# Layer-norm projection and causal softmax attention: two stages, or one unrolled block with the first maxima moved between the projection's matmuls

### What is the reference?

```python
x = x + _L0_attn_ref(_layernorm(x, axis=-1), L0_attn_Wq, L0_attn_Wk, L0_attn_Wv, L0_attn_Wout)

def _L0_attn_ref(x, Wq, Wk, Wv, Wout):        # 16 heads of 16
    q = jnp.einsum('bld,dhe->blhe', x, Wq)
    k = jnp.einsum('bld,dhe->blhe', x, Wk)
    v = jnp.einsum('bld,dhe->blhe', x, Wv)
    a = jnp.einsum('bqhd,bkhd->bhqk', q, k) / Dh ** 0.5
    mask = jnp.tril(jnp.ones((1, 1, Lq, Lq), dtype=jnp.bool_))
    a = jnp.where(mask, a, NEG_INF)
    a = jax.nn.softmax(a, axis=-1)
    o = jnp.einsum('bhqk,bkhd->bqhd', a, v)
    return jnp.einsum('blhe,hed->bld', o, Wout)
```

### What does the change do?

`project` as a stage of its own is gone, with its loop and its barriers. Its work is unrolled into the block of `attend`, in one static order that `project_order` makes: the steps of a tile are the four q and k products ("q") and two halves of v ("v"), and from the third tile on each step is followed by three units of the maxima of the first four query tiles. What is left of these 160 units follows behind the projection, and `attend_order` starts with them made. x, its transposition, the parts and v have two buffers each in place of one; the products use two score banks, v a third, and the transpositions the bank of the sums. Each tile is loaded back from DRAM right behind its own stores. `pb`, `ob` and the second buffers of keys and values lie where the projection's buffers were.

```diff
-LOOP_SEMS = 54
+LOOP_SEMS = 72
-def project(nc, io, k, ps, scr):
...
+LEAD = 4
+PER_STEP = 3
+HEAD_SCALE = (DH ** -0.5, 1.0)
+def project_order():
+    maxima = [u for u in MAXIMA if u[0] < LEAD]
+    order = [("load", 0), ("load", 1), ("stats", 0), ("apply", 0), ("turn", 0, 0), ("turn", 0, 1), ("stats", 1), ("apply", 1)]
+    done = turned = 0
+    def step(*items):
+        nonlocal done, turned
+        order.extend(items)
+        if items[0][1] < 2:
+            return
+        for u in maxima[done:done + PER_STEP]:
+            order.append((DIAGONAL,) + u[:2] if u[2] == DIAGONAL else ("m",) + u)
+        done += len(maxima[done:done + PER_STEP])
+        if turned < LEAD - 1 and done >= 2 * PER_STEP + sum(u[0] <= turned for u in maxima):
+            order.append(("t", turned))
+            turned += 1
+    for i in range(NT):
+        if i + 2 < NT:
+            order.append(("load", i + 2))
+        step(("q", i, 0))
+        step(("q", i, 1), ("rest", i, 0))
+        step(("v", i, 0), ("rest", i, 1), ("store", i, 0))
+        if i + 1 < NT:
+            order.append(("turn", i + 1, 0))
+        step(("q", i, 2))
+        if i + 2 < NT:
+            order.append(("stats", i + 2))
+        if i + 1 < NT:
+            order.append(("turn", i + 1, 1))
+        step(("q", i, 3), ("rest", i, 2))
+        if i + 2 < NT:
+            order.append(("apply", i + 2))
+        step(("v", i, 1), ("rest", i, 3), ("store", i, 1))
+    for u in maxima[done:]:
+        order.append((DIAGONAL,) + u[:2] if u[2] == DIAGONAL else ("m",) + u)
+    for n in range(turned, LEAD - 1):
+        order.append(("t", n))
+    return order
...
 def attend_order():
-    at = {"s": 0, "m": 0, "a": 0, "t": 0}
+    at = {"s": 0, "m": sum(u[0] < LEAD for u in MAXIMA), "a": 0, "t": LEAD - 1}
...
 def attend(nc, io, k, ps, scr):
-    order = attend_order()
+    order = project_order() + attend_order()
...
+    VPROJ, XTURN = 2, AV
...
+        with ExitStack() as early:
+            eb = lambda n, shape, dt=F32: early.enter_context(nc.sbuf_tensor(n, shape, dt))
+            x, xn, xt = eb("x_a", [P, 2, SUB, D]), eb("xn_a", [P, SUB, D]), eb("xt_a", [P, 2, DC, T])
+            rest = eb("rest", [P, 4, T])
+            w = eb("w_qkv", [P, 3, DC, D])
+            qkp = eb("part", [P, 2, 2, 3, DC, T], BF16)
+            v = eb("v_a", [P, 2, SUB, H, 2 * DH])
+        pb = sb("pb", [P, PSLOTS, G, T])
+        kb.append(sb("kb1", [P, G, N], BF16))
+        vb.append(sb("vb1", [P, N // P, G * 2 * DH]))
...
             def _(sp):
+                    elif st[0] == "store":
+                        store_parts(n, 1)
+                        sp.wait_ge(sem["v"], 2 * n + 2)
+                        sp.dma_start(scr.v.rearrange("(i s p) n -> i p s n", s=SUB, p=P)[n],
+                                     v[:, n % 2].rearrange("p s h e -> p s (h e)")).then_inc(sem["v_out"], 16)
+                        sp.wait_ge(sem["q_out"], 48 * (n + 1))
+                        load_q(n)
+                        sp.wait_ge(sem["k_out"], 48 * (n + 1))
+                        load_k(0, n)
+                        sp.wait_ge(sem["v_out"], 16 * (n + 1))
+                        load_v(0, n)
...
             def _(pe):
+                    if st[0] == "q":
+                        i, o = st[1:]
+                        a, c = o // DC, o % DC
+                        if (i, o) == (0, 0):
+                            pe.wait_ge(wsem["in_"], 48)
+                        if o == 0:
+                            pe.wait_ge(sem["xt"], DC * (i + 1))
+                        if 4 * i + o >= 2:
+                            pe.wait_ge(sem["rest"], 4 * i + o - 1)
+                        for ic in range(DC):
+                            mm = pe.matmul(ps[:, o % 2, :], w[:, a, ic, c * P:(c + 1) * P], xt[:, i % 2, ic, :],
+                                           start=(ic == 0), stop=(ic == DC - 1))
+                        mm.then_inc(sem["qk_ps"], 1)
+                        continue
...
-def build(nc, io, out, stages=("project", "attend", "mix", "nystrom")):
+def build(nc, io, out, stages=("attend", "mix", "nystrom")):
-        if "project" in stages:
-            project(nc, io, k, ps, scr)
```

More of the change, by code:

```diff
@@ L462, in attend_order @@
     N = len(CHUNKS)
-    at = {"s": 0, "m": 0, "a": 0, "t": 0}
+    at = {"s": 0, "m": sum(u[0] < LEAD for u in MAXIMA), "a": 0, "t": LEAD - 1}
     pe = act = dve = copied = 0.0
-    exp_end, s_free, m_free, summed, max_end, rows, asked = [], [], [], [], {}, {}, {}
+    exp_end, s_free, m_free, summed, asked = [], [], [0.0] * MSLOTS, [], {}
+    max_end, rows = {LEAD - 1: 0.0}, {n: 0.0 for n in range(LEAD - 1)}
     tiled = False
@@ L544, in attend @@
             [f"rows_in{i}" for i in range(QSLOTS)] + [f"stored{i}" for i in range(OSLOTS)] + \
-            ["scores", "probs", "cut", "summed", "max_ps", "max_used", "neg_max", "turned", "out_sb", "dve", "ones", "ones_b", "mask"]
-    order = attend_order()
+            ["x_in0", "x_in1", "pool", "var", "rstd", "xn", "xt_ps", "xt", "qk_ps", "v_ps", "p1", "rest", "p2", "p3", "v", "q_out", "k_out", "v_out",
+             "scores", "probs", "cut", "summed", "max_ps", "max_used", "neg_max", "turned", "out_sb", "dve", "ones", "ones_b", "mask"]
+    order = project_order() + attend_order()
     ring = [st for st in order if st[0] in ("m", "t", DIAGONAL)]
@@ L554, in attend @@
     AV, RING = SSLOTS, SSLOTS + 1
+    VPROJ, XTURN = 2, AV
+    OTHERS = ("load", "stats", "apply", "rest", "store")
     NTL = len(ORDER)
@@ L561, in attend @@
         stored = [sem[f"stored{i}"] for i in range(OSLOTS)]
-        kb = [sb(f"kb{p}", [P, G, N], BF16) for p in range(2)]
-        vb = [sb(f"vb{p}", [P, N // P, G * 2 * DH]) for p in range(2)]
+        wsem = stage_sems(ctx, nc, "projw", ["in_", "ones"])
+        kb = [sb("kb0", [P, G, N], BF16)]
+        vb = [sb("vb0", [P, N // P, G * 2 * DH])]
         qb = sb("qb", [P, QSLOTS, G, T], BF16)
-        pb = sb("pb", [P, PSLOTS, G, T])
         mx = sb("mx", [P, 2, G, SUB, 2 + NT - 1])
@@ L570, in attend @@
         cr = sb("cr", [2 * G, 2, T], BF16)
+        st, mv, rstd = sb("st_a", [P, SUB, 6]), sb("mv_a", [P, SUB, 2]), sb("rstd_a", [P, SUB])
+        onesb = sb("onesb", [SROWS - KROWS, T], BF16)
+        with ExitStack() as early:
[8 more added lines that the diff above has]
+        vb.append(sb("vb1", [P, N // P, G * 2 * DH]))
         ob = sb("ob", [P, OSLOTS, T])
-        onesb = sb("onesb", [SROWS - KROWS, T], BF16)
         def uses(n, slots):
@@ L618, in send_rows, with store_parts @@
                         sp.dma_start(qb[KROWS:SROWS, n % QSLOTS, j], cr[2 * j:2 * j + 2, n % 2]).then_inc(rows_in[n % QSLOTS], 16)
-                def load_tile(i):
-                    load_k(0, i)
-                    load_q(i)
-                    load_v(0, i)
-                load_tile(0)
-                load_tile(1)
-                sp.wait_ge(sem["ones_b"], 1)
-                load_ones(0)
-                load_tile(2)
+                def store_parts(i, a):
+                    done = (sem["q_out"], sem["k_out"])[a]
+                    sp.wait_ge(sem["p3"], 4 * i + 2 * a + 2)
+                    for m in range(3):
+                        sp.dma_start((scr.q, scr.k)[a].rearrange("a (c p) (i n) -> i a p c n", c=DC, n=T)[i, m],
+                                     qkp[:, i % 2, a, m]).then_inc(done, 16)
@@ new lines, in load_x, with load_w @@
+                def load_x(i):
+                    if i >= 2:
+                        sp.wait_ge(sem["xn"], SUB * (i - 1))
+                        sp.wait_ge(sem[f"x_in{i % 2}"], 16 * (i // 2))
+                    sp.dma_start(x[:, i % 2], io["L0_attn_x"].rearrange("o (i s p) d -> (o i) p s d", s=SUB, p=P)[i]).then_inc(sem[f"x_in{i % 2}"], 16)
+                def load_w():
+                    for i, name in enumerate(("L0_attn_Wq", "L0_attn_Wk", "L0_attn_Wv")):
+                        sp.dma_start(w[:, i], io[name].rearrange("(c p) h e -> p c (h e)", p=P)).then_inc(wsem["in_"], 16)
@@ L630, in _ @@
                 for st in order:
                     n = st[1]
-                    if st[0] == "t":
+                    if st[0] == "load":
+                        load_x(n)
+                        if n == 0:
+                            load_w()
+                    elif st == ("store", 0, 0):
+                        store_parts(0, 0)
+                        sp.wait_ge(sem["ones_b"], 1)
+                        load_ones(0)
+                    elif st[0] == "store" and st[2] == 0:
+                        store_parts(n, 0)
+                    elif st[0] == "store":
[9 more added lines that the diff above has]
+                        load_v(0, n)
+                    elif st[0] == "t":
@@ L633, in _ @@
                         send_rows(n)
-                        if n + 3 < NT:
-                            load_tile(n + 3)
                     elif st[0] == "s" and G * CHUNK_NO[st[1:3]] + st[3] == G * LAST_CHUNK[n] + G - 1 and n + QSLOTS < NTL:
```

(95 more changed lines are left out.)

### What did one profiled run look like?

How to read it: one execution, slowest core, us unless ns; L and a number is a source line. 1 busy time by engine, 2 the same in 40 slices (tenths; PEclk the granted TensorE clock), 3 DMA queues, 4 the chain that set the end, 5 groups by cost and what they waited for, 6 DMA issues and landing times. The chain is left out here.

```text
span 2623.6 us, 38122 instructions
## 1 busy us (share of the span) xinstructions
PE 2384.7 (91%) x13660; PEld 1028.9 (39%) x13660; DVE 1901.9 (72%) x4142; ACT 1440.9 (55%) x2836; POOL 281.1 (11%) x406
## 2 busy tenths in 40 slices
PE   5758989999999999999999999995688989799898
PEld 3333323333333343333333333321344444466455
DVE  3328879999988888998988888820355555688676
ACT  1323546666777777777777777774111111477454
POOL 3220000000000001100000000001111110100353
PEclk9877989999999999999999999997699999899899
DMA  3453310000111000310000000002101010000001
GB/s 101 153 175 88 85 52 21 21 1 11 31 31 26 27 22 21 101 41 11 11 11 11 1 5 5 5 9 70 35 25 48 24 48 0 1 1 1 1 25 41
DMA packets 93676, 91.84 MB, mean 35 GB/s; under 512 B 10417, under 2 KB 80961, under 8 KB 93505
## 3 DMA queue, kind: packets, MB, share of 16 engines
q1 hardware_dynamic: 93504, 89.62, 11.5%
HBM read 55.37 MB, written 33.82 MB: 34 GB/s over the span
## 5 line engine op out<-in xcount | busy, mean ns | idle before, releaser
L740 ACT ACTIVATE pb<-ps 128x512 f32<-128x512 f32 (+3 forms) x2304 | 1088.1, 587 | 515.3 <-PE ps L709 513.3
L762 DVE TENSOR_REDUCE mx<-ps 128x1 f32<-128x512 f32 (+3 forms) x2176 | 1234.2, 636 | 153.7 <-PE ps L675 150.9
L709 PE MATMUL ps<-qb,kb 98*128 98x512 bf16 (+3 forms) x2304 | 797.1, 367 | 26.4 <-DMA qb<-cr 12.9
L675 PE MATMUL ps<-kb,qb 96*128 96x512 bf16 (+3 forms) x2176 | 743.3, 368 | 7.9 <-DVE mx L762 5.1
L724 PE MATMUL ps<-pb,vb 128*32 128x512 f32 (+2 forms) x4608 | 516.3, 566 | 0.4 <-POOL pb L792 0.4
L709 PEld LDWEIGHTS ps<-qb,kb 98*128 98x128 bf16 x2304 | 220.0, 97 | 402.2 <-ACT pb L740 231.3
L675 PEld LDWEIGHTS ps<-kb,qb 96*128 96x128 bf16 x2176 | 204.4, 98 | 353.0 <-DVE mx L762 221.9
L922 PE MATMUL ps<-w_e,xt_c 128*128 128x512 f32 x512 | 237.9, 613 | 21.9 <-ACT xt_c L1036 21.9
L792 POOL TENSOR_SCALAR_AFFINE_SELECT pb<-pb 128x512 f32<-128x512 f32 x128 | 81.2, 635 | 1537.0 <-ACT pb L740 1537.0
L724 PEld LDWEIGHTS ps<-pb,vb 128*32 128x32 f32 x4608 | 120.4, 109 | 233.6 <-issue 142.8
L922 PEld LDWEIGHTS ps<-w_e,xt_c 128*128 128x128 f32 x512 | 96.3, 195 | 136.4 <-issue 105.6
(11 more groups left out here) (257 smaller groups left out, 1879.5 us busy)
## 6 DMA issues: line engine op xcount, KB each, us to landing
kb<-k_parts SPq DMA_DIRECT2D x192, 64.0 KB, 2.8
qb<-q_parts SPq DMA_DIRECT2D x192, 64.0 KB, 2.5
v_ones<-v_a SPq DMA_DIRECT2D x8, 1024.0 KB, 7.0
vb<-v_ones SPq DMA_DIRECT2D x32, 256.0 KB, 3.5
attn_sums<-ob SPq DMA_DIRECT2D x32, 256.0 KB, 2.2
q_parts<-part SPq DMA_DIRECT2D x24, 256.0 KB, 2.5
k_parts<-part SPq DMA_DIRECT2D x24, 256.0 KB, 4.8
x_a<-in_L_attn_x SPq DMA_DIRECT2D x8, 512.0 KB, 4.7
```

The lines of the kernel that those rows point to most:

```text
L675: pe.matmul(ps[:, bank, 0:wide], qb[0:KROWS, n % QSLOTS, j, s * P:(s + 1) * P], kb[g % 2][0:KROWS, j, b * T:b * T + wide], start=True, sto ...
L709: pe.matmul(ps[:, u % SSLOTS, o:T], kb[g % 2][0:SROWS, j, c * P:(c + 1) * P], qb[0:SROWS, n % QSLOTS, j, o:T], start=True, stop=True).then ...
L740: act.activation(pb[:, q % PSLOTS, j, o:T], ps[:, u % SSLOTS, o:T], ACT.Exp).then_inc(sem["probs"], 1)
L762: dve.tensor_reduce(mx[:, n % 2, j, s, at:at + 1], ps[:, bank, 0:wide], AX, ALU.max).then_inc(sem["max_used"], 1)
```

### How fast was the old version?

| | before |
|---|---|
| median of 3 runs, us | 2632.6 (2626.24 to 2633.01) |
| the profiled execution's own time, us | 2625.34 |
| its span, us | 2623.6 |
| mean granted TensorE clock | 0.954 |
| TensorE matmul busy, us (share) | 2384.7 (91%) |
| VectorE busy, us (share) | 1901.9 (72%) |
| ScalarE busy, us (share) | 1440.9 (55%) |
| first matmul of the projection, us | 34.15 |
| first matmul of the attention's maxima, us | 199.23 |
| first scores, us | 216.51 |

### Faster or slower?

Faster: a run takes 3.2% less time than it did.

| | before | after |
|---|---|---|
| median, us | 2632.81 (4 runs) | 2548.64 (4 runs, 2540.74 to 2553.06) |
| ratio, 95% interval | 1 | 0.968 (0.9646 to 0.9714) |
| the profiled execution's own time, us | 2625.34 | 2544.62 |
| its span, us | 2623.6 | 2542.9 |
| mean granted TensorE clock | 0.954 | 0.957 |

The change is 84 us faster by the medians, 81 us by the profiled spans. The first exponential comes 7.0 us later than before, and the stretch of exponentials is 89.5 us shorter; 217.2 + 1592.0 against 224.2 + 1502.5 leaves 82.5 us at the end of the attention, which is the whole gain.

A forecast was written before the change was run, and what follows sets the result against it. Nothing was full in the projection, VectorE's row maxima held the attention's start, and TensorE bounded everything from about 400 us. Savings of 56 us by an earlier build-up and 9 us of idle TensorE made 65 us: 2568 us, range 2545 to 2600.

The forecast's parts named there:

- The main cause: Projection and attention's start: 160 row maxima move forward into VectorE's idle time, so scores start with them done, not some 25.
- Scores begin near 212 us: End of projection: two tiles at 14 us, six at 19 us to 176 us, then 52 maxima alone; before, near 217 us.
- The 52 maxima behind the projection: Between projection and scores: the maxima left over run alone at 0.69 us each, from 176 us to near 212 us.
- It is there at 264 us, 56 us earlier: Attention's start: the before kernel's state at 320 us, some 180 maxima and 109 exponentials, is reached by 264 us.
- I count 9 us of them as gone: Attention in 350:400: of 9.9 us of idle TensorE, put down to the maxima's lead still being built, 9 us vanish.
- A maximum's matmul is 0.22 us of TensorE: Attention's start: each maximum already made saves 0.88/4 = 0.22 us of a 0.66 us pair; 89 of them are subtracted.
- The way to the other side: Projection: one static order ties four engines; stalls make tiles 30 us instead of 19, gain gone, 2635 us; slower 0.04.

The follow-up runs named there:

- both cuts: Kernel before, old order: non-diagonal reductions read half their columns, and scores' matmuls read 96 rows instead of 98, so no score waits for the rows; 2589.81 us.
- the rows' cut: Kernel before, full reductions: scores' matmuls read 96 rows instead of 98, leaving out the row maxima and the wait for their DMA; 2609.56 us.

### Why was the prediction right in its direction and range, and off in two sizes?

The prediction was 2568 us with a range of 2545 to 2600; measured are 2548.6 us, a ratio of 0.968 (0.9646 to 0.9714). The gain was forecast at 65 us and is 84 us.

**The main cause** was forecast: the row maxima that must be ahead of the scores are made while VectorE has idle time in the projection, and the scores start with their full lead of 150 to 160 units. From its first exponential to its last the kernel before takes 1592.0 us and the changed one 1502.5 us. With the projection merged in but no maxima made ahead that stretch stays at 1592.3 us and the kernel at 2614.3 us. With the maxima of two tiles ahead it is 1578.2 us and 2581.9 us; with all 160 made in one piece behind the projection it is 1503.3 us, but the first exponential moves to 271.6 us, and the kernel takes 2596.7 us. So 15 us come from the merging without barriers, and the rest from a full lead that costs only 21.4 us at the start instead of 69 us.

**The total is closer than its terms.** By the prediction's terms the scores would begin 5 us earlier than before and some 60 us would be saved behind that. They began 7.0 us later, and 89.5 us were saved. The two errors, 12 us and 30 us, partly cancel, and that is luck.

**Scores begin near 212 us: missed by 12 us.** The first exponential begins at 224.2 us. The prediction gave the first two tiles 14 us each and the other six 19 us each. Told by the last remainder of each tile (VectorE's step in the split into three parts), the first took 13 us, the next five 24 us each (42.5 to 162.7 us) and the last two 14.5 us each (to 191.7 us). VectorE's own work was not what held the five: x was late. The one DMA queue issues the stores of a tile, waits for them, issues the 13 loads back, and only then the next x. SyncE's issues in the kernel after (start, length, instruction):

```profile
47.49 4.60 SPq L521 DMA_DIRECT2D qb<-q_parts  x6
52.13 2.77 SPq L533 DMA_DIRECT2D kb<-k_parts  x6
54.95 0.43 SPq L539 DMA_DIRECT2D vb<-v_ones  x1
55.49 0.44 SPq L561 DMA_DIRECT2D x_a<-in_L_attn_x  x1
```

and VectorE's waits between 30 and 200 us in the kernel after:

```profile
DVE st_a L99 <- DMA x_a<-in_L_attn_x: 39.9, 5, 13.0
DVE rest L794 <- ACT part L733: 8.5, 5, 2.6
```

In the kernel before that wait for x was 0.4 us in the same stretch. The five waits fall in the five slow tiles, and the last two tiles, for which no x is left to load, took 14.5 us with their maxima. With no maxima between the steps the five took 23.4 us each and VectorE waited 65.6 us for x, and the last two took 10.0 us each. So the maxima were nearly free where x was late, and it is the tiles' own pace that the prediction had wrong: it counted engines and not the order of the queue. That it is the queue is read from the traces; no run changed its order. The 52 maxima behind the projection took about as long as forecast, 33 us against 36 us.

**"It is there at 264 us, 56 us earlier": missed by 26 us.** This step let the changed kernel make, from its first score on, only 109 scores and some 20 maxima to reach what the kernel before has at 320 us. The 109 exponentials are there at 290 us, 30 us earlier; 12 us of the miss are the late start. In the rest the state compared was the wrong one: by 290 us the changed kernel has 256 maxima, where the kernel before has 180 at 320 us. The changed order keeps pairing scores with maxima, so the rest of the gain comes later.

**"I count 9 us of them as gone": this term of the sum was mis-sized.** It took the lead to be built by 400 us, and counted only TensorE's 9.9 us of idle time in 350:400. At 400 us the maxima led by 95 units and at 600 us by 139; the changed kernel is 54 us ahead at the first point and 81 us at the second. Instead of 56 and 9 us the whole build-up, from the first exponential on, gave 89.5 us, and the late start took 7.0 us of it. The idle time itself had a cause that the prediction did not name: 7.8 of the 9.9 us are one wait for the rows of maxima that come by DMA, and so are 3.0 of the 5.4 us in 260:280, which it put down to VectorE.

**"A maximum's matmul is 0.22 us of TensorE" is a true figure and the wrong price.** The figure is right by luck: the row it was taken from, four matmuls in 0.88 us, holds one with 512 columns and three with 384. At a granted clock of 1.00 matmuls with 512 columns start 0.22 us apart:

```profile
380.74 0.38 PE L709 MATMUL ps<-qb,kb 98*128 98x512 bf16 x1
380.96 0.38 PE L675 MATMUL ps<-kb,qb 96*128 96x512 bf16 x1
381.18 0.38 PE L709 MATMUL ps<-qb,kb 98*128 98x512 bf16 x1
```

In four orders of the merged kernel the stretch to the last maximum takes 0.66 us for each maximum still to be made, from 2275 down to 2144 of them. The 131 maxima that the change makes earlier are worth 89.5 us, 0.68 us each. All of it is gained by the 601st exponential; behind that both kernels take 1110.8 us. By arithmetic 131 x 0.22 = 29 us of it are TensorE's own work. Another 34 us is the part of two limits that stand in for each other. With VectorE's reductions halved the kernel before is 7.2 us faster up to the 601st exponential, while TensorE's waits for the rows of the maxima grow from 12.9 to 25.4 us; with those waits alone gone it is 15.1 us faster; with both cuts, 33.8 us. The remaining 27 us or so are not settled. In the run with both cuts ScalarE makes 270 exponentials in 400:600 against 303 in the changed kernel with halved reductions, with TensorE's matmuls waiting for VectorE for under 2 us in 205:600 and for no row, so the static order of the build-up is the likely place; this was not isolated. Working the order out anew for halved reductions points the same way: by 600 us it made 20 more exponentials and 199 more maxima than the old order with the same reductions. But it let the maxima run so far ahead that the kernel took 2680.5 us.

The share of busy time hid this. TensorE was busy 98.39 and 98.70 us of 100 in 400:500 and 500:600 of the kernel before, and yet made 128 and 137 exponentials, where the changed kernel makes 150 and 152. The two rows of the kernel before:

```profile
400.00:500.00 100.00, 98.39 (x576) 32.82 (x569) 91.67 (x161) 62.33 (x129) 2.54 (x4) 1.00 0.07 14
500.00:600.00 100.00, 98.70 (x592) 34.06 (x591) 91.92 (x161) 65.19 (x139) 5.08 (x8) 1.00 0.08 21
```

The Trainium skill says in "Perfetto Trace Analysis", section "Tensor Engine Instruction (MATMUL, LD_WEIGHTS)", that the profiler estimates the end of a TensorE instruction and does not observe it. This case's trace fits that: the three matmuls above are recorded as 0.38 us each though they start 0.22 us apart, and one that had waited for VectorE, also at a clock of 1.00, is recorded as 0.39 us, so spaced matmuls can fill the record without filling the engine:

```profile
264.25 0.39 PE L675 MATMUL ps<-kb,qb 96*128 96x512 bf16 x1 [0.21 <-DVE mx L762]
```

**The way to the other side**, a projection slowed to 30 us a tile by one static order of four engines, came about half of the way in the five tiles that waited for x, 24 us against 19 us. Over the last six tiles it was 20.8 us a tile, as the last two were faster than forecast.

### What carries over to other kernels?

Where one producer must be a fixed number of units ahead of its consumer, price a unit of lead at the steady pace of the pair, and not at the busy time of one engine; in this kernel that price, 0.66 us, came near the measured 0.68 us. The lead is worth the most when it is made where that producer's engine is idle anyway (21 us spent at the start, 89 us given back), and little when it is made alone (69 us spent, 89 us given back, with all 160 in one piece). Count the consumer's instructions by window to see how long a lead is being built: a busy share of 98% said nothing of it. And when stages are merged, write down the order of the one DMA queue as well as those of the engines.

### What did the runs show of the hardware?

- Halving the columns of a reduction does not halve its time: a 128x512 one out of PSUM took 683 ns in the kernel before, and with the reductions halved the median, at 256 columns, was 423 ns.
- TensorE's lower clock outlasted a wait, and began before it. In the kernel before TensorE waited for a DMA from 365.6 to 373.4 us. The granted clock was at 0.50, the 1.2 GHz level, already in 364:366, when TensorE had been busy 2.92 us of 4, and stayed there behind the wait until about 379 us; from 380 us on it was 1.00 again:

```profile
360.00:364.00 4.00, 2.92 (x8) 0.69 (x7) 3.96 (x8) 0.00 (x0) 0.00 (x0) 0.80 0.46 131
364.00:366.00 2.00, 1.63 (x3) 0.21 (x2) 2.00 (x4) 0.00 (x0) 0.00 (x0) 0.50 0.49 116
366.00:372.00 6.00, 0.00 (x0) 0.00 (x0) 1.36 (x3) 0.00 (x0) 0.00 (x0) 0.50 0.72 178
372.00:378.00 6.00, 4.57 (x11) 1.64 (x12) 2.16 (x4) 3.28 (x6) 0.00 (x0) 0.50 0.35 107
378.00:380.00 2.00, 2.00 (x7) 0.79 (x6) 1.68 (x3) 1.44 (x4) 0.00 (x0) 0.63 0.49 114
380.00:400.00 20.00, 19.80 (x126) 6.92 (x127) 17.52 (x32) 13.53 (x27) 0.00 (x0) 1.00 0.04 11
```

- Taking one limit away made another wait grow: with halved reductions TensorE's waits for the rows went from 12.9 to 25.4 us, the longest from 7.8 to 10.6 us. The 9.5 us that this cut gave back in the stretch understate what VectorE costs there: with the waits for the rows gone as well, the stretch was 39.9 us shorter, where the rows' cut alone gave 18.2 us.
